# Two attentions and a feed-forward on eight cores: the turned maxima and sums move from the ring of the maxima to the score banks, and the layers' weights are loaded in 60 pieces

**Trace summary.** The page is one execution under the profiler, slowest core; times in us unless marked ns, Lnnn a source line. Parts: engine busy times, 40 slices in busy tenths (PEclk is TensorE's granted clock), DMA queues, the critical chain, the costliest instruction groups (busy, mean ns, idle before and its releaser), DMA issues. The chain is left out here.

```text
span 656.5 us, 15899 instructions; the slowest of 8 cores (639.8 to 656.5 us)
## 1 busy us (share of the span) xinstructions
PE 575.8 (88%) x6590; PEld 356.5 (54%) x6590; DVE 468.5 (71%) x942; ACT 383.0 (58%) x825; POOL 154.2 (23%) x169
## 2 busy tenths in 40 slices
PE   2989999899969999999997596699999999999885
PEld 1534445555535555555543344557757768757664
DVE  5558898688848889898830899657657667667735
ACT  2752467577737777777797043645744754754631
POOL 3665003032200600000000252063062072072011
PEclk9989999899979999999998786699999999999989
DMA  8595316324391421110001400000000000000000
GB/s 233 131 140 140 69 36 101 88 72 122 89 120 35 122 77 35 35 33 6 2 3 35 126 1 0 1 1 1 1 1 0 1 1 1 1 0 2 1 9 32
DMA packets 24936, 31.30 MB, mean 48 GB/s; under 512 B 6468, under 2 KB 21668, under 8 KB 24864
## 3 DMA queue, kind: packets, MB, share of 16 engines
q1 hardware_dynamic: 20848, 21.28, 13.5%
q0 software_dynamic: 3296, 8.93, 6.6%
q10 hardware_dynamic: 720, 0.07, 0.1%
HBM read 24.76 MB, written 4.92 MB: 45 GB/s over the span
## 5 line engine op out<-in xcount | busy, mean ns | idle before, releaser
L575 DVE TENSOR_REDUCE max_part<-ps_ring 128x2 f32<-128x1024 f32 x192 | 228.6, 1220 | 39.8 <-PE ps_ring L778 38.8
L717 ACT ACTIVATE pe_in<-ps_s 128x487 f32<-128x487 f32 (+1 forms) x192 | 101.6, 581 | 44.7 <-PE ps_s L822 42.8
L717 ACT ACTIVATE x_in<-ps_s 128x487 f32<-128x487 f32 (+1 forms) x192 | 98.7, 577 | 28.4 <-PE ps_s L822 28.4
L822 PE MATMUL ps_s<-part 98*32 98x487 bf16 (+3 forms) x1024 | 76.8, 327 | 5.3 <-issue 2.9
L778 PE MATMUL ps_ring<-part 96*32 96x512 bf16 (+1 forms) x736 | 69.9, 382 | 6.3 <-DVE max_part L575 6.1
L822 PE MATMUL ps_s<-q_stack,k_stack 98*32 98x243 bf16 (+3 forms) x1024 | 73.5, 320 | 2.0 <-ACT x_in L717 2.0
L778 PE MATMUL ps_ring<-k_stack,q_stack 96*32 96x512 bf16 (+1 forms) x736 | 68.0, 385 | 5.5 <-DVE max_part L575 5.4
L838 PE MATMUL ps_o<-pe_in,v_pad 128*32 128x365 f32 x512 | 59.9, 472 | 5.2 <-issue 4.8
L838 PE MATMUL ps_o<-x_in,v_pad 128*32 128x365 f32 x512 | 61.0, 482 | 0.0
L1654 ACT ACTIVATE lscores<-lscores,s_bias,s_scale 128x256 f32<-128x256 f32 x80 | 46.8, 586 | 19.0 <-DVE s_bias L1843 19.0
L822 PEld LDWEIGHTS ps_s<-part 98*32 98x32 bf16 x1024 | 36.6, 97 | 34.3 <-issue 8.6
(11 more groups left out here) (216 smaller groups left out, 1028.3 us busy)
## 6 DMA issues: line engine op xcount, KB each, us to landing
k_scratch<-part SPq DMA_DIRECT2D x12, 256.0 KB, 6.2
wqkv_sb<-in_L_ffn_wqkv POOLq DMA_DIRECT2D x2, 1536.0 KB, 8.0
w_sb<-in_L_ffn_w POOLq DMA_DIRECT2D x2, 1364.0 KB, 6.4
part<-k_scratch SPq DMA_DIRECT2D x8, 192.0 KB, 3.4
k_stack<-k_scratch SPq DMA_DIRECT2D x7, 192.0 KB, 3.2
w_sb<-in_L_ffn_w POOLq DMA_DIRECT2D x2, 640.0 KB, 5.1
pe_in<-in_const_pe SPq DMA_DIRECT2D x2, 512.0 KB, 7.6
wqkv_sb<-in_x SPq DMA_DIRECT2D x2, 512.0 KB, 11.5
```

The lines of the kernel that those rows point to most:

```text
L575: nc.vector.reduce_max(to, use_bank(i)[0:rows, :, :], AX_X).then_inc(ring_left, 1)
L717: nc.scalar.activation(probs[pair % P_BUFS][:, lo:hi], ps_s[step % S_BUFS][:, 0:hi - lo], ACT.Exp, scale=DH1 ** -0.5).then_inc(exp_done, 1)
L822: mm = nc.tensor.matmul(ps_s[step % S_BUFS][at, to:to + b - a], k_stack[u][0:STACK, k + at.start:k + at.stop], q_stack[u][0:STACK, a:b], s ...
```

**Starting point.**

- time, median of 3 runs: 659.56 us (658.96 to 665.81)
- the profiled execution: 658.33 us, span 656.5 us (core 6)
- spans of cores 0 to 7: 640.3, 646.7, 647.8, 643.6, 650.0, 639.8, 656.5, 655.2 us
- TensorE matmuls: busy 575.8 us, 88% of the span
- VectorE: 468.5 us, 71%
- ScalarE: 383.0 us, 58%
- GpSimd: 154.2 us, 23%
- mean granted TensorE clock of core 6: 0.957
- largest hole of TensorE in the loop that nothing releases, core 5: 1.2 us
- in 240 to 280 us (inside the loop): TensorE 37.47, VectorE 35.46, ScalarE 30.05 us busy of 40

**Reference program.**

```python
def _L0_attn_ref(x, Wq, bq, ...):
    h = x + positional_encoding
    q, k, v = (h @ W + b).reshape(b, s, 16, 16)   # for each of the three
    scores = jnp.einsum('bshd,bthd->bhst', q, k) / np.sqrt(DH)
    attn = jax.nn.softmax(scores, axis=-1)
    out = jnp.einsum('bhst,bthd->bshd', attn, v).reshape(b, s, d) @ Wo + bo
    return layernorm(h + out) * gamma + beta

def _L0_ffn_ref(x, wqkv, q_scale, k_scale, wo, ln_g, ln_b, w1, b1, w2, b2):
    for l in range(2):
        x = _layer(x, wqkv[l], q_scale[l], k_scale[l], wo[l], ln_g[l], ln_b[l], w1[l], b1[l], w2[l], b2[l])
    return x

x = x + _layernorm(_L0_attn_ref(_layernorm(x), ...))
x = x + _layernorm(_L0_ffn_ref(_layernorm(x), ...))
```

**Modification.** The turned maxima and the turned sums leave the ring and take their place in the sequence of score banks (three banks); the ring is for maxima alone. The maxima are split into their high and low bf16 parts by GpSimd before they are turned, the turn is one bf16 matmul against the identity instead of an f32 transpose, and ScalarE copies the result, and likewise the turned sums, from the bank to SBUF; VectorE normalises from that copy. The first head's turn takes a bank of the stage ahead of the loop. The layers' weights, which were four bursts of up to 1536 KB a transfer, become 60 turns of one larger piece each (up to 256 columns of one 128-row chunk of wqkv, a quarter of w1's columns, a chunk of wo or w2), most with one small vector beside it, and one turn is issued for every five uses of the score banks.

```diff
@@ -167,7 +168,7 @@
-        front_uses += [("v", i) for i in range(2, V_PIECES)]
+        front_uses += [("v", i) for i in range(2, V_PIECES - 1)] + [("rows", 0), ("v", V_PIECES - 1)]
...
@@ -213,7 +216,8 @@
-        WEIGHTS_AT = 18
+        WEIGHTS_FROM, WEIGHTS_EVERY = 6, 5
+        assert WEIGHTS_FROM * S_PER + sum(len(lw.pieces()) for lw in lws) * WEIGHTS_EVERY < (H1 - 1) * S_HEAD
...
@@ -293,6 +300,26 @@
+        s_order = [("score", 0, 0, unit) for unit in range(S_PER)]
+        for at in range(H1 * PAIRS):
+            for unit, place in enumerate(("first", "second", "third", "weighed")):
+                if place != "weighed" and at + 1 < H1 * PAIRS:
+                    s_order.append(("score", *divmod(at + 1, PAIRS), unit))
+                s_order += [u for u in pair_uses[at][place] if u[0] != "max"]
+        s_order.append(("sums", H1 - 1))
+        s_at = {u: i for i, u in enumerate(s_order)}
+        def s_bank(i):
+            return ps_s[i % S_BUFS]
+        def s_count(n, pair, unit):
+            return s_at["score", n, pair, unit] + 1
+        def rows_copied(n):
+            return (rows_out, 1) if n == 0 else (s_left, s_at["turn", n] + 1)
...
@@ -310,9 +337,11 @@
-        before = ([("max", 0, c) for c in range(MUNITS)] + [("turn", 0)] + [("max", 1, c) for c in range(EARLY_FIRST)])
-        use_order = before + [u for n in range(H1) for pair in range(PAIRS) for u in uses_in(n, pair)]
-        use_order.append(("sums", H1 - 1))
+        TURN_BEHIND = 2
+        before = ([("max", 0, c) for c in range(MUNITS)] + [("max", 1, c) for c in range(TURN_BEHIND)] + [("turn", 0)]
+                  + [("max", 1, c) for c in range(TURN_BEHIND, EARLY_FIRST)])
+        use_order = [u for u in before if u[0] == "max"] + [u for n in range(H1) for pair in range(PAIRS)
+                                                            for u in uses_in(n, pair) if u[0] == "max"]
...
@@ -415,17 +444,17 @@
-                    sp.wait_ge(s_ready, (n - U_BUFS + 1) * S_HEAD)
+                    sp.wait_ge(s_ready, s_count(n - U_BUFS, PAIRS - 1, S_PER - 1))
                 load_q(sp, n, loaded[n % U_BUFS])
...
-                sp.wait_ge(ring_left, use_at["turn", n] + 1)
+                sp.wait_ge(*rows_copied(n))
                 for r in range(MAX_ROWS):
                     sp.dma_start(q_stack[u][PAIR_ROWS + r:PAIR_ROWS + r + 1, :].rearrange("o (t c) -> o t c", c=P),
-                                 max_rows[:, r, :]).then_inc(rows_loaded[u], 16)
+                                 max_rows[r * Q_TILES:(r + 1) * Q_TILES, :]).then_inc(rows_loaded[u], 16)
...
@@ -443,6 +472,8 @@
+            pool.wait_ge(ident_loaded, 16)
+            nc.gpsimd.tensor_copy(ident_16[:], ident[:]).then_inc(ident_cast, 1)
...
@@ -489,10 +520,28 @@
-            loads = [load for lw in lws for load in (lw.load_attention, lw.load_feed_forward)]
-            for n, load in enumerate(loads):
-                pool.wait_ge(s_ready, (2 * n + 1) * S_HEAD + WEIGHTS_AT)
-                load(pool, weights)
+            def split(n):
+                pool.wait_ge(neg_ready, n + 1)
+                if n == 1:
+                    pool.wait_ge(rows_ps, 1)
+                elif n > 1:
+                    pool.wait_ge(s_ready, s_at["turn", n - 1] + 1)
+                nc.gpsimd.tensor_copy(max_split[:, 0], max_neg[:]).then_inc(split_hi, 1)
+                pool.wait_ge(split_hi, n + 1)
+                nc.gpsimd.tensor_tensor(max_split[:, 1], max_neg[:], max_split[:, 0], ALU.subtract).then_inc(split_ready, 1)
+            pool.wait_ge(ones_set, U_BUFS)
+            split(0)
+            turns = [turn for lw in lws for turn in lw.pieces()]
+            work = [(s_count(0, WEIGHTS_FROM, 0) + n * WEIGHTS_EVERY, 1, n) for n in range(len(turns))]
+            work += [(s_count(*divmod(done_in[n], PAIRS), 0), 0, n) for n in range(1, H1)]
+            for at, kind, n in sorted(work):
+                if kind == 0:
+                    split(n)
+                else:
+                    pool.wait_ge(s_ready, at)
+                    for to, src in turns[n]:
+                        pool.dma_start(to, src).then_inc(weights, 16)
...
@@ -576,39 +625,33 @@
                 dve.wait_ge(ring_left, use_at["max", n, MUNITS - 1] + 1)
+                if n > 0:
+                    dve.wait_ge(split_ready, n)
                 nc.vector.tensor_reduce(max_neg[:], max_part[:, n % 2], AX_X, ALU.max, negate=True).then_inc(neg_ready, 1)
-            def take_maxima(n, i):
-                turned = use_bank(i)[0:Q_TILES, 0, 0:P]
-                nc.vector.tensor_copy(max_rows[:, 0, :], turned).then_inc(rows_hi, 1)
-                dve.wait_ge(rows_hi, n + 1)
-                nc.vector.tensor_tensor(max_rows[:, 1, :], turned, max_rows[:, 0, :],
-                                        ALU.subtract).then_inc(ring_left, 1)
-            def normalise(n, i):
-                turned = use_bank(i)[:, 0, 0:Q_TILES * V_COLS].rearrange("p (j h v) -> p h j v", h=2, v=V_COLS)
+            def normalise(n):
+                turned = turned_sums[:].rearrange("p (j h) v -> p h j v", h=2)
+                dve.wait_ge(s_left, s_at["sums", n] + 1)
                 if n > 0:
-                    dve.wait_ge(ring_left, use_at["sums", n - 1] + 1)
+                    dve.wait_ge(attn_ready, n)
                 nc.vector.reciprocal(recip[:], turned[:, :, :, DH1]).then_inc(recip_ready, 1)
...
                     recip[:].rearrange("p h (j o) -> p h j o", o=1).broadcast_to([P, 2, HALF_SLOTS, DH1]),
-                    ALU.mult).then_inc(ring_left, 1)
+                    ALU.mult).then_inc(attn_ready, 1)
             def use(what):
-                i = use_at[what]
-                dve.wait_ge(ring_filled, i + 1)
                 if what[0] == "max":
+                    i = use_at[what]
+                    dve.wait_ge(ring_filled, i + 1)
                     reduce(what[1], what[2], i)
                         row_max(what[1])
-                elif what[0] == "turn":
-                    take_maxima(what[1], i)
-                else:
-                    normalise(what[1], i)
+                elif what[0] == "sums":
+                    normalise(what[1])
...
@@ -695,30 +738,55 @@
             take_part1(11)
-            for i in range(2, V_PIECES):
+            for i in range(2, V_PIECES - 1):
                 take_v(i)
+            act.wait_ge(rows_ps, 1)
+            nc.scalar.copy(max_rows[:], front_bank("rows", 0)[0:MAX_ROWS * Q_TILES, 0:P]).then_inc(rows_out, 1)
+            take_v(V_PIECES - 1)
...
-                    act.wait_ge(ring_filled, use_at["sums", n - 1] + 1)
+                    act.wait_ge(s_ready, s_at["sums", n - 1] + 1)
                 nc.scalar.copy(sums, ps_o[:, 0:O_COLS]).then_inc(sums_out, 1)
+            def exponentials(n, pair, unit, i):
+                at = n * PAIRS + pair
+                if unit == 0 and at >= P_BUFS:
+                    act.wait_ge(weighed, at - P_BUFS + 1)
+                lo, hi = s_cuts[unit], s_cuts[unit + 1]
+                nc.scalar.activation(probs[at % P_BUFS][:, lo:hi], s_bank(i)[:, 0:hi - lo], ACT.Exp,
+                                     scale=DH1 ** -0.5).then_inc(s_left, 1)
+            def take_rows(n, i):
+                act.wait_ge(rows_loaded[(n - 1) % U_BUFS], 16 * ROW_LOADS * ((n - 1) // U_BUFS + 1))
+                nc.scalar.copy(max_rows[:], s_bank(i)[0:MAX_ROWS * Q_TILES, 0:P]).then_inc(s_left, 1)
+            def take_turned(n, i):
+                if n > 0:
+                    act.wait_ge(attn_ready, n)
+                nc.scalar.copy(turned_sums[:], s_bank(i)[:, 0:Q_TILES * V_COLS].rearrange("p (j v) -> p j v", v=V_COLS)
+                               [:, :, 0:DH1 + 1]).then_inc(s_left, 1)
             act.wait_ge(cleared, 2)
-            for step in range(H1 * S_HEAD):
-                pair, unit = step // S_PER, step % S_PER
-                act.wait_ge(s_ready, step + 1)
-                if unit == 0 and pair >= P_BUFS:
-                    act.wait_ge(weighed, pair - P_BUFS + 1)
-                lo, hi = s_cuts[unit], s_cuts[unit + 1]
-                nc.scalar.activation(probs[pair % P_BUFS][:, lo:hi], ps_s[step % S_BUFS][:, 0:hi - lo], ACT.Exp,
-                                     scale=DH1 ** -0.5).then_inc(exp_done, 1)
-                if step >= S_HEAD and step % S_HEAD == 1:
-                    take_sums(step // S_HEAD - 1)
-            take_sums(H1 - 1)
+            for i, what in enumerate(s_order):
+                if what == ("sums", H1 - 1):
+                    take_sums(H1 - 1)
+                act.wait_ge(s_ready, i + 1)
+                if what[0] == "score":
+                    n, pair, unit = what[1:]
+                    exponentials(n, pair, unit, i)
+                    if n > 0 and pair == 0 and unit == S_PER - 1:
+                        take_sums(n - 1)
+                elif what[0] == "turn":
+                    take_rows(what[1], i)
+                else:
```

(100 more changed lines are left out.)

2 lines of the change are left out of this document (1 added, 1 removed).

**Forecast.** TensorE was taken to set the pace in the first attention's loop. 659.6 - 12 (pieces) - 3 (ring) gave about 644 us, taken as 643 because a core without holes showed 640; 8 in 10 between 634 and 655.

**Effect.** The edit saved 3.4% of the run time.

| | before | after |
|---|---|---|
| median | 659.56 us | 639.5 us (633.57 to 649.84) |
| ratio | | 0.9658, 95% interval 0.9577 to 0.9739 |
| span of the slowest core | 656.5 us (core 6) | 635.5 us (core 0) |
| spans, cores 0 to 7 | 639.8 to 656.5 us, 16.7 apart | 635.5, 628.7, 626.9, 628.4, 633.3, 627.7, 624.9, 630.8 us |
| loop of the first attention, slowest to fastest core | 284.3 to 270.8 us | 261.4 to 253.1 us |

What follows compares the result with a forecast made beforehand.

Steps and rivals of the forecast that it cites:

- the second term: First attention's loop: moving the turns out of the ring, 7 us saved less 4 us for ScalarE's copies, net about -3 us.
- the step from there to 643: Slowest core's total: lowered from about 644 us to 643, since a core without holes already showed 640.
- TensorE sets the pace, and its own waits are the loss: First attention's loop: TensorE paces, VectorE and ScalarE mostly wait; idle 10.6 us for maxima, 4.0 for exponentials, holes 4.8 and 2.9.
- The ring gives back 7 of 10.6 us: First attention's loop: with maxima alone in the ring, about 7 of TensorE's 10.6 us waiting for VectorE should go.
- ScalarE's copies add 4 us: First attention's loop: 15 waits already cost 4.0 us at a 0.48 us copy; 32 copies of about 0.3 us may add 4.
- Pieces remove the holes, 12 us on the slowest core: Weight loads in the first attention: spaced smaller pieces remove both holes, 7.7 us, and half-clock stretches, about 4: together 12 us.
- Instruction fetch stuck behind 1.5 MB of weights: Core 6's bigger hole, 4.8 us, just behind a whole-matrix weight transfer: read as instruction fetch stuck behind it.
- half-clock stretches: Behind both holes on core 6: 2.5 us lost at one and a like loss at the other, about 4 us.
- The other side: Score banks: both turns stall them half a microsecond or more, 32 times, costing 16 us; holes remain; about 667 us; slower: 0.04.
- Its other half: Weight loads: holes remain because instruction fetches still meet pieces; part of the case for about 667 us.
- GpSimd's split: First attention's loop: the split has two pairs of slack, 4 us, and does not show in the time.

**Why the prediction was right in its total and wrong in its split.**

The time, 639.5 us, lay within the 634 to 655 us of the forecast and near its 643. The forecast was 12 us from loading the weights in pieces and 3 us from moving the turned maxima and sums to the score banks. Measured, the second term was far too small, and the first did not come in full; the total is near because the two errors have opposite signs, which is luck. The terms make 644.6 us; the step from there to 643, from a core that ended at 640, finds no support in the runs: with no hole on any core the spans still lay between 636.7 and 645.5 us. "The loop" is the loop over heads and key tiles of the first attention. A "hole" is a stretch in which TensorE stands there and the profile names nothing that it waits for.

**What made the kernel faster.** The main cause is the new placement of the turns, with what comes with it. A turn is the product on TensorE that transposes a head's maxima or its sums; it left the ring (two buffers that VectorE reduces) for the score banks (three PSUM banks that ScalarE reads). It took the loop of a core without holes from 269.0 to 252.5 us, 16.5 us less on every core. The 269.0 us are those of the kernel before with only the weights in pieces, the 252.5 us those of the changed kernel with no weights in the loop. About 5 us of the 16.5 (up to 7 if holes cost there what they cost before) came from ScalarE's copy of the sums standing one exponential later, and 3.1 us from the turned sums. The other 6 to 8 us came from the turned maxima: their bank, the bf16 product, and the cast and subtraction taken off VectorE, which no run separates.

**What the pieces added.** They removed holes, which differ from core to core, and the metric is the slowest core. On the mean of the eight cores the loop took 275.4 us before, 262.7 with the new placement alone, 269.0 with the pieces alone and 256.6 with both: 12.7 and 6.4 us for the parts, 18.8 for the whole. In the time of the slowest core the pieces count for more: by their ratios (0.9768 for the placement alone, 0.9709 to 0.9828; 0.9776 for the pieces alone, 0.9753 to 0.9800) each part alone was worth about 15 us, and both together 22.6 us (20 by the medians), as holes came back. In the profiled executions the slowest core lost 12.6 us to holes before and 8.0 us after, and 16.5 + 4.6 = 21.1 us is the whole difference between the loops of those two cores (281.6 and 260.5 us); the spans differ by 21.0 us.

**"TensorE sets the pace, and its own waits are the loss": right.** Its waits of 10.8 us for VectorE and 4.7 us for ScalarE in the loop went to 0 and 1.0 us, 14.5 us less, and the loop without holes lost 16.5.

**"The ring gives back 7 of 10.6 us": too small.** All of it went. The trace of before had 28 such waits, two a head, and there were two turns a head in a ring of two buffers. With the turned sums put back into the ring there were 14, 5.2 us. So one wait a head goes with each kind of turn, and no other cause is left in the row.

**"ScalarE's copies add 4 us": the step that failed.** The waits for ScalarE fell instead. The prediction read the 15 waits of the kernel before as the price of a 0.48 us copy, and charged 32 more copies at that price. They were the price of the place of that copy, ahead of an exponential whose bank TensorE needed next. With nothing changed but that place, one exponential later, the waits fell from 4.7 to 0.7 us and the loop, less its holes, from 269.0 to 263.8 us or less. The change moves this copy too, and the diff shows it (the copy is made behind unit S_PER - 1, not behind unit 1), but the prediction did not price it. Work of 7.7 us added to ScalarE cost no measurable wait, as the engine was idle for nearly a fifth of the loop also after the change: 32.5 us of 40 busy, in 240 to 280 us.

**"Pieces remove the holes, 12 us on the slowest core": right for the kernel before, not in full in this one.** With the pieces alone in the kernel before, no core had a hole, all eight loops took 269.0 us, and the time was 647.3 us, 14.8 us less by the ratio. Together with the new placement, holes of 0.4 to 5.7 us a core came back. With no weights in the loop they were gone; with the 60 large pieces in it and the 46 small vectors taken out they were gone too (252.5 us on all eight cores). So the holes of this kernel need the small vectors; large pieces alone make none.

**"Instruction fetch stuck behind 1.5 MB of weights": the fetch fits the kernel before, the 1.5 MB does not.** On core 6 before, TensorE stood from 187.2 to 192.0 us, with five of a group of eight products issued. No wait for data or for a buffer stands inside such a group:

```profile
186.43 0.78 PE L838 MATMUL ps_o<-pe_in,v_pad 128*32 128x365 f32 x5
192.00 0.82 PE L838 MATMUL ps_o<-pe_in,v_pad 128*32 128x365 f32 x2 [4.79 <-issue]
```

GpSimd's queue in 185 to 187 us, then the queues in 189 to 191 us (packets, MB, share of 16 engines):

```profile
q0 software_dynamic: 28, 0.01, 103.9%
```

```profile
q0 software_dynamic: 36, 0.05, 85.3%
q8 instruction: 1, 0.02, 3.1%
```

The last packet of the 1.5 MB matrix had started by 183 us. Ahead of the hole the time is taken by 14 packets of 1024 bytes, 2.4 us each, of the q_scale and k_scale vectors behind the matrix (the other 14 packets are of 4 bytes and took 9 ns). No run has whole matrices without the vectors, so what the matrices add is open. The one packet of the instruction queue ends at 190.4 us, and TensorE goes on at 192.0. In all nine holes of over a microsecond in the kernel before, on seven cores, TensorE goes on 1.3 to 1.6 us after such a packet ends. That the fetch is what TensorE waits for is read from this order; no run changed the fetch itself. The Trainium skill, in "Runtime: NRT & Kernel Launch", section Instruction fetch mechanics, says that each engine's instruction memory is refilled in blocks of 16 KiB by a DMA queue of its sequencer's own. The page of the kernel before agrees in size: 52 packets for 0.85 MB, 16.3 KB each. The Trainium skill, in "DMA: Bandwidth & Descriptors", section Specifications, asks for 512 bytes or more in a transfer for full rate. The rows that the scale vectors put into a partition are 128 and 256 bytes (16 and 32 KB over 128 partitions), which agrees in direction. Size alone does not explain it, as the same 2048-byte packets took 0.6 us on core 2 of the changed kernel and 2.2 us on core 4.

**What the prediction did not have: late rows.** The holes that came back in the changed kernel are mostly another wait. The first score product of a head needs its turned maxima, which a small transfer (12 packets of 256 bytes) stores just ahead of it. With no weights in the loop this transfer is through 2.2 us after its issue. Among the scale vectors it took 5 and 8 us on core 4, and TensorE stood at the first products of heads 1 and 2 for 2.1 and 3.5 us, until 0.8 us after the last packet. Over the eight cores these two places hold 20.0 of 22.7 us of holes. The packet of the instruction queue at 107.5 us on that core does not fit the pattern of before, as it ends only 0.5 us ahead of TensorE, and none came near the hole at 87 us. Two holes of this kernel, of 1.0 us each on cores 1 and 5, follow an instruction packet as before, by 1.3 us. This too is read from the order of times; no run moved the rows' transfer or the vectors by single steps.

**The clock behind the holes.** The prediction gave 4 us of the 12 to half-clock stretches. On core 6 before, the holes were 7.7 us and cost 12.6, so 4.9 us came on top. In stretches of 2 us the granted clock was 0.50, 0.50 and 0.76 from 192 to 198 us, and 0.50 and 0.68 from 122 to 126 us, which is 4.1 us of full-clock work lost: the size was right. The reading behind it was lucky in part: it took 2.5 us from 190 to 195 us, of which TensorE stood for 2.0 anyway; 1.5 us were lost there and 1.0 us in the 5 us behind. The granted clock of 0.51 is the lower of TensorE's two levels, 1.2 in place of 2.4 GHz, and each of the longest holes (4.8 us before, 3.5 us after) has such a stretch behind it.

**The other side.** Two turns a head stalling the three score banks for half a microsecond each, 667 us, did not come about: no wait for a turn in a score bank shows in the loop, and all waits for ScalarE together are 1.0 us. Its other half, that a fetch can still meet the pieces, came in small: the two holes of 1.0 us. GpSimd's split, 0.19 us for each of its two steps, did not show either, as forecast.

**What to carry to other kernels.**

When two small uses share a ring with the large ones, count the waits, and compare the count with the number of small uses: 28 waits and 30 turns suggest that all of them go with the turns, and they did. The price of a small copy is set by what stands behind it in its engine's order, not by its length; before charging added work at the price of a present wait, look in the timeline at what that wait releases. And price a transfer in the middle of a busy stretch by what it holds up as well as by its bytes: 46 small vectors among large pieces cost a core up to 8.9 us here, and large pieces of 128 to 170 KB nothing. A hole under which the profile names no releaser can have different causes in two versions of a kernel: look at whether it opens inside a group of products or at an instruction that waits for a transfer, and at when that transfer's packets ended.

**What was not expected of the hardware.**

- Packets of 1024 bytes took 2.4 us each, 14 of them 103.5% of the 16 engines' time over 2 us, where 4096-byte packets of the large pieces took 0.26 us (core 4 of the changed kernel). They belong to vectors broadcast from one row of HBM to 128 partitions. Whether the short rows, the one source row or the traffic around them makes them slow is open.
- The same vectors took 25.3% of the engines over 76 to 112 us on core 4 of the kernel before with the pieces, with no hole, and 44.4% in the changed kernel, with holes of 2.1 and 3.5 us. In the first the rows of heads 1 and 2 ended 0.95 and 2.16 us ahead of the product that needs them; in the second the product had to wait for them. Why the packets were slower there is open.
- Holes cost more than they last, as the clock falls behind them: 7.7 us cost 12.6 on core 6 before, 5.7 us cost 8.9 on core 4 after, the latter with a further 1.1 us wait for rows.
- Eight cores without holes run the same loop to within 0.2 us (252.4 to 252.6 us), so nearly the whole spread of 13.5 us between the loops of before was holes and the clock behind them.
